# Joined: sums of squares paired on VectorE, some destination rows gathered a stage earlier and staged in DRAM, two groups' rows gathered in the preparation

### What does this kernel compute?

```python
h = relu(layernorm(x)); x = x + gcn(h)        # first: gathers x[src], x[dst]; degree-scaled
h = relu(layernorm(x)); x = x + weighted(h)   # second
h = relu(layernorm(x)); x = x + gat(h)        # project, softmax, attend
...
deg  = segment_sum(ones, dst) + 1             # the histogram stage counts these
msgs = xw[src] * (dinv[src] * dinv[dst])      # layer 1
...
out  = segment_sum(h[src] * alpha, dst) + bias   # layer 3, the attention stage
mean = mean(out, axis=0); var = var(out, axis=0) # needs sums of out and out*out over nodes
```

### What does the change do?

The output rows that go into the sums for mean and variance are multiplied by the mask on VectorE, added in pairs there, and their sums taken by two 256-column products for each group in place of eight of 128 columns; the own-row products of the next group move between the sums of this one, and the message buffers become rings of four. The destination rows of groups 4, 8, ..., 48 are gathered during the histogram, stored to DRAM (`XD`) by SyncE and loaded again as whole tiles in the first layer. The rows of groups 1 and 2 are gathered in the preparation, by indices that ScalarE's queue loads from the edge lists.

```diff
@@ -37,6 +37,7 @@
 HT = NT // 2
 GT = 4
 NGE = NT // GT
+NX = (NGE - 1) // 4
 SLOTS = NT * RW
...
@@ -213,6 +214,7 @@
         self.s_scattered = m.ring("rows_scattered", 4)
         self.s_bound = m.sem("bound_gathered")
         self.s_first_idx = m.sem("first_idx")
+        self.s_own = m.ring("own_gathered", NX)
         self.gathered = [0] * 4
...
@@ -327,6 +330,10 @@
                            base=0, pattern=[[-1, 128]], channel_multiplier=1).then_inc(s_id, 1)
         pool.iota(eidi[:, :, :], [[HT * EPT, 2], [1, RW + 1]], base=-1, channel_multiplier=EPT).then_inc(s_iota, 1)
         pool.iota(sloti[:, :, :], [[HT * RW, 2], [1, RW + 1]], base=N, channel_multiplier=RW).then_inc(s_iota, 1)
+        for g in (1, 2):
+            for w, (dst, idx) in enumerate(((kp.Xs[g], kp.irs[g]), (kp.Xd[g], kp.ird[g]))):
+                pool.wait_ge(s_ix[2 * (g - 1) + w], 16 * GT)
+                gather_rows(pool, dst, a["x"], idx, kp.s_gathered[g])
 
...
@@ -438,6 +445,11 @@
 
     @block.scalar
     def _(act):
+        for g in (1, 2):
+            for w, (idx, edge) in enumerate(((kp.irs[g], "src"), (kp.ird[g], "dst"))):
+                for q in range(GT):
+                    o = (g * GT + q) * EPT - 1
+                    act.dma_start(idx[:, q:q + 1], a[edge][o:o + RW].rearrange("(p a) -> p a", a=1)).then_inc(s_ix[2 * (g - 1) + w], 16)
         act.wait_ge(s_f, 11)
...
@@ -505,6 +517,8 @@
     psP = m.ps("prefix", [128, 512])
     s_set, s_d, s_one, s_pe, s_pre, s_sd, s_st = (sem("constants"), sem("dve"), sem("one_hot"), sem("counted"), sem("prefix"),
...
+    D = [sb(f"d{j}", [RW, GT, 128]) for j in range(NX)]
+    s_dg, s_ds = kp.s_own, sem("own_stored")
...
@@ -517,17 +531,26 @@
 
...
-        for g in range(4):
-            gate(kp, pool, kp.s_first_idx, g + 1)
+        for j in range(NX):
+            gather_rows(pool, D[j], a["x"], kp.dsti[:, 4 * (j + 1) * GT:(4 * (j + 1) + 1) * GT], s_dg[j])
+        for g in (0, 3):
+            gate(kp, pool, kp.s_first_idx, max(g + 1, 3))
             gather_rows(pool, kp.Xs[g], a["x"], kp.irs[g], kp.s_gathered[g])
             gather_rows(pool, kp.Xd[g], a["x"], kp.ird[g], kp.s_gathered[g])
 
     @block.sync
     def _(sp):
+        def keep(j):
+            sp.wait_ge(s_dg[j], 16 * GT)
+            sp.dma_start(slot_rows(T["XD"], j), D[j][:, :, :]).then_inc(s_ds, 16)
+
+        for j in range(NX):
+            keep(j)
         sp.wait_ge(s_d, 19)
...
+        sp.wait_ge(s_ds, 16 * NX)
 
...
@@ -538,9 +561,9 @@
...
-        for g in range(4):
+        for g, ready in ((0, 3), (3, 1)):
             dve.tensor_copy(kp.irs[g][:, :], kp.srci[:, g * GT:(g + 1) * GT])
-            dve.tensor_copy(kp.ird[g][:, :], kp.dsti[:, g * GT:(g + 1) * GT]).then_inc(kp.s_first_idx, 1)
+            dve.tensor_copy(kp.ird[g][:, :], kp.dsti[:, g * GT:(g + 1) * GT]).then_inc(kp.s_first_idx, ready)
 
...
@@ -658,9 +681,10 @@
...
+    e_s1, s_own = m.ring("e_x1_stored", 2), sem("own_loaded")
...
     gathered, _ = kp.counts(3 * GT, 0)
+    kp.gathered[0] -= 16 * GT * NX
     block = m.ctx.enter_context(nc.Block())
...
@@ -678,6 +702,12 @@
...
+
+    def complete(t, u):
+
+        if u:
+            return landed(t, u, 4, 3 * GT)
+        return landed(t, 0, 4, 2 * GT) + 16 * GT
 
...
@@ -689,6 +719,9 @@
...
+            if u == 0 and there(t, NGE) and not before(t, 4):
+                gate(kp, sp, e_x1, t - 3)
+                sp.dma_start(Xd[0][:, :, :], T["XD"].rearrange("(k p) d -> p k d", p=RW)[:, bass.ds(t - 4, GT), :]).then_inc(s_own, 16)
             if there(t, NGE):
...
@@ -731,8 +764,11 @@
             gather_rows(pool, Rd[u], T["R"], irs[u], s_rows[u])
             if not before(t, 4):
                 gate(kp, pool, e_m, (t - 3) * GT)
+            if not before(t, 4):
                 gather_rows(pool, Xs[u], a["x"], irs[u], s_rows[u])
+            if u and not before(t, 4):
                 gate(kp, pool, e_x1, t - 3)
+            if u and not before(t, 4):
                 gather_rows(pool, Xd[u], a["x"], ird[u], s_rows[u])
 
...
@@ -758,7 +794,9 @@
...
-            dve.wait_ge(s_rows[u], landed(t, u, 4, 3 * GT) + gathered[u])
+            dve.wait_ge(s_rows[u], complete(t, u) + gathered[u])
+            if u == 0 and not before(t, 4):
+                dve.wait_ge(s_own, landed(t - 4, 0, 4))
             for w, x in enumerate((Xs[u], Xd[u])):
                 for q in range(GT):
                     ins = dve.bn_stats(st[r][0:RW, 2 * XD + w * GT + q, :], x[:, q, :])
@@ -1709,20 +1747,22 @@
     sb, sem = m.sb, m.sem
...
-    M = [sb(f"m{i}", [RW, GT, MW]) for i in range(2)]
-    U = [sb(f"u{i}", [RW, GT, MW]) for i in range(2)]
+    M = [sb(f"m{i}", [RW, GT, MW]) for i in range(4)]
+    U = [sb(f"u{i}", [RW, GT, MW]) for i in range(4)]
     den = sb("den", [RW, GT, H])
...
+    SM = [sb(f"sm{i}", [RW, 2, 2, 128]) for i in range(2)]
     row = sb("row", [1, 256])
     psO = [m.ps(f"o{i}", [128, 1024]) for i in range(2)]
-    psN = m.ps("norm", [128, 1024])
+    psN = m.ps("norm", [128, 512])
...
@@ -1756,19 +1796,22 @@
 
     @block.vector
     def _(dve):
-        def body(t, u):
-            r = u % 2
-            if there(t, NGE):
-                cols = bass.ds(t * GT, GT)
-                dve.wait_ge(s_ge[u], landed(t, u, 4))
-                dve.wait_ge(s_gd[u], landed(t, u, 4))
-                if not before(t, 2):
-                    dve.wait_ge(s_co, (t - 1) * GT)
-                for dst, src, p, done in ((M[r], Ge[u], sx.P, s_m), (U[r], Gd[u], sx.PS, s_u)):
+        def weigh(g, s):
+            if there(g, NGE):
+                cols = bass.ds(g * GT, GT)
+                dve.wait_ge(s_ge[s], landed(g, s, 4))
+                dve.wait_ge(s_gd[s], landed(g, s, 4))
+                if not before(g, 4):
+                    dve.wait_ge(s_co, (g - 3) * GT)
+                for dst, src, p, done in ((M[s], Ge[s], sx.P, s_m), (U[s], Gd[s], sx.PS, s_u)):
                     dve.tensor_tensor(dst[:, :, 0:128].rearrange("p q (h c) -> p q h c", h=H),
                                       src[:, :, :].rearrange("p q (h c) -> p q h c", h=H),
                                       p[:, cols, :].unsqueeze(3).to_broadcast([RW, GT, H, C]), ALU.mult)
                     dve.tensor_copy(dst[:, :, 128:MW], p[:, cols, :]).then_inc(done, 1)
+
+        weigh(0, 0)
+
+        def body(t, u):
             g, s = t - 2, (u - 2) % 4
             rg = s % 2
             if there(g, NGE):
@@ -1780,80 +1823,94 @@
                 dve.wait_ge(s_de, g + 1)
                 dve.reciprocal(rec[:, :, :], den[:, :, :]).then_inc(s_fr, 1)
                 dve.wait_ge(s_fr, g + 1)
+                dve.tensor_tensor(rec[:, :, :], rec[:, :, :],
+                                  kp.lastc[:, bass.ds(g * GT, GT)].unsqueeze(2).to_broadcast([RW, GT, H]), ALU.mult).then_inc(s_mk, 1)
+                dve.wait_ge(s_mk, g + 1)
                 for b in range(2):
                     ins = dve.tensor_tensor(kp.rows(g)[:, 2 * b:2 * b + 2, :].rearrange("p q (h c) -> p q h c", h=H),
                                             num[:, b, :, 0:128].rearrange("p q (h c) -> p q h c", h=H),
                                             rec[:, 2 * b:2 * b + 2, :].unsqueeze(3).to_broadcast([RW, 2, H, C]), ALU.mult)
                 ins.then_inc(s_o, 1)
-
-        steps(dve, NGE, 3, 3, body)
+            weigh(t + 1, (u + 1) % 4)
+            g, s = t - 4, u
+            if there(g, NGE):
+                dve.wait_ge(s_sq, g + 1)
+                if not before(g, 2):
+                    dve.wait_ge(s_n, g - 1)
+                dve.tensor_tensor(SM[s % 2][:, :, 0, :], kp.rows(g)[:, 0:2, :], kp.rows(g)[:, 2:4, :], ALU.add)
+                dve.tensor_tensor(SM[s % 2][:, :, 1, :], OQ[s][:, 0:2, :], OQ[s][:, 2:4, :], ALU.add).then_inc(s_ad, 1)
+
+        steps(dve, NGE, 5, 3, body)
...
     @block.scalar
     def _(act):
-        def carry(g, r, q):
+        def carry(g, s, q):
             if not there(g, NGE):
                 return
+            r = s % 2
             if q == 0:
                 act.wait_ge(s_m, g + 1)
             if before(g, 1) and q == 0:
-                act.activation(M[r][0:1, q, :], kp.zrow[0:1, 0:MW], ACT.Copy).then_inc(s_ci, 1)
+                act.activation(M[s][0:1, q, :], kp.zrow[0:1, 0:MW], ACT.Copy).then_inc(s_ci, 1)
                 return
             act.wait_ge(s_co, g * GT + q)
             rp, o = (r, column(q - 1)) if q else (1 - r, column(GT - 1))
-            act.activation(M[r][0:1, q, :], psO[rp][0:1, o:o + MW], ACT.Copy).then_inc(s_ci, 1)
-
-        def body(t, u):
-            g1, r1 = t - 1, (u - 1) % 2
-            carry(g1, r1, 0)
-            carry(g1, r1, 1)
+            act.activation(M[s][0:1, q, :], psO[rp][0:1, o:o + MW], ACT.Copy).then_inc(s_ci, 1)
+
+        def body(t, u):
+            g1, s1 = t - 1, (u - 1) % 4
+            carry(g1, s1, 0)
+            carry(g1, s1, 1)
             g, s = t - 3, (u - 3) % 4
             if there(g, NGE):
```

(100 more changed lines are left out.)

### What does the profiler show before the change?

One profiled execution on the slowest core, in us unless ns is written; L12 is line 12 of the kernel. 1 busy time (PEld: TensorE's weight loads), 2 busy tenths in 40 slices (PEclk: granted clock), 3 DMA queues, 4 the chain that ended last, 5 costly groups with the idle time before them and its releaser, 6 DMA issues. The chain is left out here.

```text
span 2886.2 us, 53025 instructions
## 1 busy us (share of the span) xinstructions
PE 2158.4 (75%) x11615; PEld 1499.1 (52%) x11615; DVE 1877.8 (65%) x8597; ACT 1788.4 (62%) x4580; POOL 1433.2 (50%) x1442
## 2 busy tenths in 40 slices
PE   3376666666664888858885899666663999999996
PEld 1154444444443677747785566433332666666663
DVE  8786767676674777758886455477775555555552
ACT  0097777777774788859994233499994444444442
POOL 5277777777774666537771000000002466666663
PEclk9898888898987999979996899899996999999998
DMA  1155555555553566646662443299997222223320
GB/s 37 40 176 159 167 159 172 154 175 154 176 157 106 141 170 172 166 132 186 198 201 62 130 114 109 68 302 307 303 308 209 64 72 72 78 81 81 78 74 24
DMA packets 443512, 413.60 MB, mean 143 GB/s; under 512 B 54123, under 2 KB 339902, under 8 KB 443338
## 3 DMA queue, kind: packets, MB, share of 16 engines
q1 hardware_dynamic: 379146, 337.34, 38.5%
q0 software_dynamic: 64192, 74.09, 10.1%
HBM read 233.85 MB, written 181.23 MB: 144 GB/s over the span
## 5 line engine op out<-in xcount | busy, mean ns | idle before, releaser
L1979 POOL DMA_INDIRECT x_bx<-t_X,k_bslot x2 | 2.0, 1016 | 646.6 <-DMA t_X<-k_S 646.2
L2238 POOL DMA_INDIRECT out_dram<-mlp_ou,mlp_iro x200 | 200.2, 1001 | 186.4 <-issue 185.8
L474 POOL DMA_INDIRECT second_xs<-t_X,second_irs x200 | 200.1, 1000 | 128.9 <-issue 50.8
L474 POOL DMA_INDIRECT first_rd<-t_R,a_irs x200 | 200.7, 1004 | 108.7 <-issue 60.3
L474 POOL DMA_INDIRECT a_xd<-in_x_dram,a_ird x200 | 213.4, 1067 | 66.4 <-issue 59.7
L2231 POOL DMA_INDIRECT mlp_xs<-t_X,mlp_irs x200 | 202.1, 1010 | 77.7 <-issue 59.7
L474 POOL DMA_INDIRECT a_xs<-in_x_dram,a_irs x200 | 206.4, 1032 | 60.9 <-issue 60.6
L474 POOL DMA_INDIRECT project_xs<-t_X,project_irs x200 | 200.7, 1003 | 63.8 <-issue 59.8
L2291 DVE TENSOR_TENSOR mlp_v<-mlp_ps_r,mlp_b 126x512 f32<-126x512 f32 x50 | 34.6, 692 | 238.7 <-ACT mlp_y L2350 235.4
L2393 PE MATMUL mlp_ps_e<-mlp_h,mlp_we 128*128 128x504 f32 x400 | 188.2, 594 | 1.2 <-ACT mlp_h L2372 1.2
L2405 PE MATMUL mlp_ps_m<-mlp_e,mlp_wn 128*128 128x504 f32 x400 | 185.3, 586 | 0.0
(11 more groups left out here) (394 smaller groups left out, 7127.5 us busy)
## 6 DMA issues: line engine op xcount, KB each, us to landing
t_X<-first_x SPq DMA_DIRECT2D x194, 256.0 KB, 3.3
first_x<-in_x_dram SPq DMA_DIRECT2D x97, 256.0 KB, 4.2
project_x<-t_X SPq DMA_DIRECT2D x97, 256.0 KB, 3.2
x_x<-t_X SPq DMA_DIRECT2D x97, 256.0 KB, 4.2
t_X<-x_x SPq DMA_DIRECT2D x97, 256.0 KB, 4.5
out_dram<-x_ou SPq DMA_DIRECT2D x97, 256.0 KB, 4.7
t_G<-second_g SPq DMA_DIRECT2D x50, 267.8 KB
t_X<-first_xo SPq DMA_DIRECT2D x50, 252.0 KB
```

The source lines that it names most:

```text
L474: pool.indirect_dma_start(dst[:, q, :], None, table, bass.IndirectOffsetOnAxis(ap=idx[:, q:q + 1], axis=0)).then_inc(s_rows, 16)
L2238: pool.indirect_dma_start(out, bass.IndirectOffsetOnAxis(ap=iro[s][:, q:q + 1], axis=0), OU[s][:, q, :], None, bounds_check=N - 1, oob_is_ ...
```

### How fast was the old version?

| | before |
|---|---|
| median time | 2882.89 us |
| profiled execution: time, span | 2887.68 us, 2886.2 us |
| busy over the span: PE, DVE, ACT, POOL | 75%, 65%, 62%, 50% |
| 300 to 400 us (first layer): PE, DVE, ACT, POOL busy | 63.83, 70.31, 72.30, 77.15 us |
| 500 to 600 us (first layer): PE, DVE, ACT, POOL busy | 67.30, 71.18, 76.66, 77.14 us |
| 1700 to 1800 us (attention): PE, DVE, ACT, POOL busy | 99.84, 54.86, 34.42, 0.00 us |

### Did it help?

New time over old: 0.9693, so faster.

The changed kernel took 2795.03 us, median of 2794.54 to 2795.33, against 2883.26 us: a ratio of 0.9693 (95% interval 0.9676 to 0.971), 88 us less. Its profiled execution took 2794.54 us with a span of 2791.4 us; that of the kernel before was 4.4 us above its median.

A forecast was written before the change was run, and what follows sets the result against it. The prediction took GpSimd's gathers to pace the first layer and the TensorE-ScalarE carry the attention group. First layer -63, histogram and preparation +5, attention -30 summed to -88 us: 2795 us, 8 in 10 between 2775 and 2825.

The forecast's parts named there:

- First layer, forecast -63: First layer: 48 gathers fewer on GpSimd at 1.32 us each, with 12 plain SyncE loads instead, 63 us less.
- a short group of eight gathers: First layer: every fourth group, 8 gathers in 10.6 us, runs into ScalarE, but the next long group gives that back.
- Histogram, forecast +4: Histogram: 64 gathers at 1.52 us take 98 us, ending near 130 instead of 127; 4 us added with the closing barrier.
- Preparation, forecast +1: Preparation: 16 added gathers, some 22 us, end about when the stage does; 1 us more.
- Attention, forecast -30: Attention stage: 0.7 us less per group, 35 over 50, less 5 for the longer drain: 30 us less.
- the fourth step: Attention group: the fourth 0.94 us carry step, stretched by last norm and own-row products; spread, four steps take 3.76 us.
- the 0.2 that was estimated: Attention group: wait for the finished output of two groups before, adding an estimated 0.2 us.
- The fill and drain of that stage, forecast 5 longer: Attention stage: a longer drain costs 5 us, taken off the 35 us gained over 50 groups.
- the way to the other side: VectorE sets attention group at 5.5 us (+41), ScalarE holds first layer's pace, histogram costs 8: about 2930 us; slower 0.03.

### Why was the prediction right, and where two of its terms were not?

The time came out as forecast, 2795 us. The main cause is the first layer: GpSimd's row gathers set its pace, 48 of them left it, and it got 64.1 us shorter. The second is the attention stage, 36.5 us shorter by the paired sums of squares. The histogram, which took in the gathers, gave 9.3 back and the preparation 1.3.

- **First layer, forecast -63.** Right in cause and size. The forecast multiplied 48 gathers by the 1.32 us that one took with its gap. Measured, 64.1 over 48 is 1.34; 61 us of it lie between GpSimd's first gather and the end of its last. With the attention stage left as it was, the layer still took 722 us and the kernel 2828.3. That a short group of eight gathers would run into ScalarE did not come: in the whole layer no gap ahead of a gather that ended on ScalarE was longer than the usual 0.3 us.
- **Histogram, forecast +4, measured +9.3.** The step that failed is the one that let GpSimd pay: 64 gathers at the 1.52 us they took before, ending just behind the stage. They took 1.32 us and ended at 116.9 us, well inside; VectorE paid instead, about 0.14 us per gather, and its one-hot loop grew from 79.0 to 87.6 us. With 44 gathers fewer in the stage the loop fell to 81.4 us. The contention was visible before the change, as gathers of 1.27 us where they take 1.00 elsewhere, but who bears it is not fixed: in the kernel before with sixteen unused semaphores, the loop took 82.9 us, the histogram 102.4 and the gathers 1.32. Measured from that trace the change costs 5 us; the other 4 of the 9.3 come from the profiled execution of before, in which GpSimd was the one that waited. The Trainium skill ("SBUF — State Buffer", Who interferes with whom) says that VectorE in some modes and GpSimd share a port pair under an exclusive lock, that the loser blocks for the whole instruction, and that "Issue order, not op shape, decides who blocks." The traces agree that either can be the one that waits, but not on the length: VectorE lost about 0.14 us to a gather of 1.0 us. That the shared port is the cause, or issue order what decides, no run here shows.
- **Preparation, forecast +1, measured +1.3.** The size was right, the reason was not. The forecast looked at the end of GpSimd's gathers, which came 4.7 us ahead of the next stage; 1.1 us of the loss stand at the start, where VectorE's first instruction waits longer for the load of the edge lists. This part alone gains nothing in the first layer (785.9 us against 787.1).
- **Attention, forecast -30, measured -36.5.** The group came out nearly as forecast, 4.01 us against 3.96; the reason was half wrong. The forecast took the carry from TensorE to ScalarE and back for the limit, and the fourth step for stretched by products standing in one place, so that spreading them would help. Before the change TensorE was busy for 99.8 of 100 us by the profile: its own work was the limit. With the own-row products moved but the eight norm products kept, a group still took 4.69 us and the stage 241.5, TensorE busy for 100 of 100. With the sums paired and the own-row products left in place, a group took 3.92 us and the stage 207.7, and one sum in each group now waited 0.45 us for the carry. Less work on TensorE for the norm sums (two products of 256 columns for eight of 128) made the gain of a group; the move was worth nothing. Both of these kernels had the message buffers as rings of four, so the rings alone gained nothing, and whether pairing needs them is not shown. In its new place an own-row product waits 0.31 us a group for the output of two groups before, near the 0.2 that was estimated.
- **The fill and drain of that stage, forecast 5 longer,** came out 3 shorter: 245.75 - 50 x 4.68 = 11.8 us before, 209.25 - 50 x 4.01 = 8.8 after. The time from the last sum to the next stage hardly changed, 7.8 us before and 7.3 after, so the longer drain did not come. The rest is in the first groups: before, the first two took 5.88 us each, with a granted TensorE clock of 0.54 over the stage's first 17.6 us (mostly the lower level, 1.2 GHz); after, the first took 4.22 and the next 3.90, with 0.70 over the first 9 us and 1.00 from there. That is not safely the change's doing: with only one set of rows gathered in the histogram and the same attention code, the first two groups took 5.09 us each and the stage 212.2.

The misses, +5 in the histogram and -6.5 in the attention stage, nearly cancelled: part of the exactness is luck. Of the way to the other side that the forecast named, the histogram's part came (9.3 us against 8) and the rest did not: the first layer did not keep its old pace, and VectorE, which was to set the attention group at 5.5 us, went from 55 to 84 of 100 us and stayed below the limit.

### What carries over to other kernels?

Where GpSimd's gathers set the pace of a stage, moving gathers into a stage in which GpSimd idles is worth their full interval, but the engines busy there may pay; price the move with either engine as the loser. An engine that is busy for 100 of 100 us has no gap to spread work into: take work off it first, and only then ask whether moving the rest between waits gains anything (here it did not). Judge a joined change by stages, since errors of opposite sign hide in a total that fits.

### What was not expected of the hardware?

Identical gathers under identical VectorE comparisons ran in two ways: 1.57 us apart with the comparisons undisturbed (0.394 us a pair), or 1.32 us apart with the pairs at 0.44 on average. The slower pace is four pairs of comparisons long (4 x 0.394 = 1.58); in the other, three pairs go by in 1.32 us and one of them is stretched to 0.53 (86.16 to 86.69 us in the histogram of the kernel after). Sixteen unused semaphores were all that differed between a trace of one and a trace of the other. A price read from one profile, such as the 1.52 us of the forecast, can belong to the rarer of two ways: seven of the eight traces kept here show the other.
